# Clearing the unused rows of the key rings: zeros by DMA in place of memsets on GpSimd

## The chip, the cores and the metric

The kernel runs on the eight cores of one Trainium2 chip. Each core has the same inputs and works on its own 128 of the 1024 tokens; nothing passes between cores. Times are device microseconds of the slowest core. Three runs of the kernel before took 498.52, 499.8 and 500.21 us (median 499.8); one more was recorded by the hardware profiler. TensorE has its matmuls (PE) and its weight loads (PEld); DVE is VectorE, ACT is ScalarE, POOL is GpSimd, SP is SyncE, which issues most of the DMAs.

## What is computed

Two transformer blocks over one sequence of 1024 tokens of width 128 and a context of 6404 rows of width 128, with 16 heads of 8. Biases and the scale and shift from the condition vector are left out here:

```
x = x + mha(q, k, v of layer_norm(x)) @ self_o_w * gate_msa       # OWN:   1024 keys
x = x + mha(q of layer_norm(x), k, v of context) @ cross_o_w      # CROSS: 6404 keys
x = x + gelu(layer_norm(x) @ mlp_w1) @ mlp_w2 * gate_mlp
return x + mha(q of ada_ln(x), k, v of ada_ln(context)) @ Wp      # LAST:  6404 keys
```

mha is softmax attention: scores / sqrt(8), softmax over the keys, times the values.

## The kernel before

**The three attentions.** OWN, CROSS and LAST run one after the other. Each has 8 pairs of heads. For a pair, TensorE makes the scores once with the queries as weights, 512 keys at a time, for VectorE to take the maxima (an "event", L1070 and L806); the maxima are turned into three more rows of the queries; then it makes the scores again with the keys as weights (L1087), ScalarE takes the exponential (L622), and TensorE sums the values (L1107).

**The key rings.** Keys are split into three bf16 parts that together have the precision of float32. They go to DRAM (`k_parts`) and come back pair by pair into four ring buffers, `ring[0]` to `ring[3]`, each 128 rows (partitions) x 6528 columns of bf16. One half of a ring, rows 0 to 63, is for the first head of the pair, rows 64 to 127 for the second. Of each half the first 3 rows hold ones (for the maxima), the next 48 the parts of the keys (6 x 8), and the last 13 are unused: `ROWS_USED` is 51. Most matmuls take the 51 rows of a half alone. Only the first two pairs of CROSS and of LAST (`PADDED`) take all 128 rows, with queries that are zero in the other half; there the unused rows must hold finite numbers, which zeros are.

**Clearing, before.** GpSimd clears `padded`, then each ring in eight memsets (L503), 32 in all, with the ones column of the CROSS values between ring 0 and ring 1. Each raises `rows_cleared`. SP waits for a ring's eight (L402) before it loads its six rows of ones (`load_ones`, L404); the own pair goes into the ring behind that (`load_pair`, L388).

**The start, to where OWN begins.** TensorE projects the keys of two own chunks of 512, ScalarE takes them out of PSUM (L566, L574), VectorE splits each into three parts: subtract (L771), cast (L772), subtract (L773). Behind the second chunk's split VectorE splits the own queries (L786 to L789), which TensorE needs to place them (L1032). Then the first seven chunks of the context are projected, split and stored (GpSimd issues these stores, L527). The other six chunks follow beside OWN (`BESIDE`), split on GpSimd.

**The order on SP's queue.** Own stores, a piece of the transposed context (`load_ctx_t(2)`), ones and own pair for ring 0, 1, 2 and 3, `load_ctx_t(3)`, the rest of the weights, two context tiles of LAST (`load_nat`, 256 KB each), then own pairs 4 to 7. Pair p + 4 goes into pair p's ring and waits for its scores (`own_scored`).

**Names.** `HALF` is 64, `PARTS` 3, `SLOTS` 4, `CTX` 6404, `OWN` the own attention. TensorE waits for `pair_loaded` and, in OWN, for `ones_loaded` ahead of a pair's first event (L1055, L1058); ahead of CROSS pair 0 also for `pads_zeroed` (the 124 columns behind the last key, cleared after OWN at L458).

Of the kernel before, what the change touches and what calls it, by code (L numbers as in the profile page):

```python
# [27 lines left out]
F32 = mybir.dt.float32  # L28
# [3 lines left out]
P = 128  # L32
# [4 lines left out]
CTX = 6404  # L37
CHUNK = 512
TILES = CHUNK // P
CTX_TILES = -(-CTX // P)  # L40
SCALE = float(DH) ** -0.5
PARTS = 3
HALF = P // 2
ROWS_USED = PARTS + 6 * DH
# [3 lines left out]
SLOTS = 4  # L48
# [10 lines left out]
CUT = 10 * CHUNK  # L59
HEAD = 2  # L60
HEAD_AT = 4
PIECES = 8
PADDED = 2
IDLE = {"finish": 1, "heads": 4, "heads_t": 1, "turn": 8, "queries": 2, "place": 5, "first": 3, "maxima": 2}

# [83 lines left out]
def block_program(nc, a, out):  # L149
# [51 lines left out]
    with ExitStack() as ctx:  # L201
# [5 lines left out]
        def sem(name):  # L207
            if name not in sems:
                sems[name] = ctx.enter_context(nc.semaphore(name))
            return sems[name]  # L210
# [5 lines left out]
        ring = [sb(f"keys{i}", [P, CTX_TILES * P], BF16) for i in range(SLOTS)]  # L216
# [123 lines left out]
        def _(sp):  # L340
# [19 lines left out]
            def load_nat(c):  # L360

                sp.wait_ge(sem("normalised"), normed_before(c) - 1)
                s = sem(f"nat_loaded{c.index % 2}")
                sp.dma_start(nat[:, c.index % 2, 0:c.full, :],
                             a["ctx"][:, c.first // P:c.first // P + c.full, :]).then_inc(s, 16)
                if c.rows % P:
                    sp.dma_start(nat[0:c.rows % P, c.index % 2, c.full, :], a["ctx_rest"]).then_inc(s, 16)
# [31 lines left out]
            load_ctx_t(2)  # L399

            def load_ones(i):
                sp.wait_ge(sem("rows_cleared"), 1 + (i + 1) * PIECES)  # L402
                for half in range(2):
                    sp.dma_start(ring[i][HALF * half:HALF * half + PARTS, :].bitcast(F32), a["ones"]  # L404
                                 ).then_inc(sem(f"ones_loaded{i}"), 16)
# [8 lines left out]
            sp.dma_start(w[:, W_EARLY:, :], a["w"][:, W_EARLY:, :]).then_inc(sem("w_loaded"), 16)  # L414
            for c in chunks["last"][:HEAD]:
                load_nat(c)
            for p in range(SLOTS, PAIRS):
                load_pair(OWN, p)

# [25 lines left out]
        def _(pool):  # L445
# [51 lines left out]
            pool.wait_ge(sem("own_q_normed"), 1)  # L497
            ones_and_zeros(pool, OWN, 4)
            nc.gpsimd.memset(padded[:, :, :].bitcast(F32), 0.0).then_inc(sem("rows_cleared"), 1)
            wide_cols = CTX_TILES * P // PIECES  # L500
            for i, r in enumerate(ring):
                for k in range(PIECES):
                    nc.gpsimd.memset(r[:, k * wide_cols:(k + 1) * wide_cols].bitcast(F32), 0.0  # L503
                                     ).then_inc(sem("rows_cleared"), 1)
                if i == 0:
                    ones_and_zeros(pool, CROSS, 4)
            step = 0

            def split(c):
# [456 lines left out]
        def _(pe):  # L966
# [69 lines left out]
            def event(at, e):  # L1036
                what, p, chunks, half = at.events[e]
                bank, _ = at.maximum_bank(e)
                if e >= 2:

                    pe.wait_ge(sem(f"{at.name}_max_free"), e - 1)
                if what == "turn":
                    pe.wait_ge(sem(f"{at.name}_max_split"), p + 1)
                    for s in range(2):
                        last = nc.tensor.transpose(ps[HALF * s:HALF * s + PARTS, bank, 0:P // 2].bitcast(BF16),
                                                   max_parts[:, p % 2, s, :], ident16[:, :])
                    last.then_inc(sem(f"{at.name}_max_scored"), 1)
                    return
                n = PAIRS * at.index + p
                if p == 0 and (e == 0 or 4 <= e < 2 * ((at.chunks + 1) // 2) - 1):  # L1050
                    keep_busy(at, "maxima" if e else "first")
                late = at is CROSS and p < SLOTS
                if half == 0 and (CUT // CHUNK in chunks if late else 0 in chunks):

                    pe.wait_ge(sem(f"pair_loaded{n % SLOTS}"), 16 * 6 * (n // SLOTS + 1))  # L1055
                if chunks[0] == 0 and half == 0:
                    if at is OWN and p < SLOTS:
                        pe.wait_ge(sem(f"ones_loaded{p}"), 16 * 2)  # L1058
                    if late:
                        pe.wait_ge(sem(f"cut_loaded{p}"), 16 * 6)  # L1060

                    pe.wait_ge(sem(f"{at.name}_q_placed"), 1 + PLACED.index(next(g for g in PLACED if p in g)))
                    if at is CROSS and p == 0:
                        pe.wait_ge(sem("pads_zeroed"), SLOTS)
                for k, c in enumerate(chunks):
                    c0, width = c * CHUNK, at.chunk_width(c)
                    rows, q = rows_of(half), queries[at.name][rows_of(half), p, :]
                    if at is not OWN and p < PADDED:
                        rows, q = slice(0, P), padded[:, p, half * P:(half + 1) * P]
                    last = nc.tensor.matmul(ps[:, bank + k, 0:width], q,  # L1070
                                            ring[n % SLOTS][rows, at.ring_at + c0:at.ring_at + c0 + width],
                                            start=True, stop=True)
                last.then_inc(sem(f"{at.name}_max_scored"), 1)
# [226 lines left out]
```

## Time and profile before

| | |
|---|---|
| median of three runs | 499.8 us (498.52 to 500.21) |
| profiled execution | 498.41 us; spans of its cores 486.5 to 496.6 us |
| TensorE, matmuls | busy 435.5 us (88%) |
| TensorE, weight loads | 207.6 us (42%) |
| VectorE | 363.0 us (73%) |
| ScalarE | 304.7 us (61%) |
| GpSimd | 125.0 us (25%) |
| DMA | 42.72 MB, mean 86 GB/s |

A span goes from the first to the last instruction of a core; the time is that of the slowest core with what lies around its span. A row of a timeline gives the start, the duration, the engine, the line, the operation and its tiles, the number of instructions merged into the row, and in brackets how long the engine sat idle before it and what ended that. "Issue" there is time in which the engine waited for nothing that the profile shows. The granted clock (PEclk) is a share of 2.4 GHz, so 0.5 is 1.2 GHz.

### The profile page before, as it was taken

To read this page: it belongs to the slowest core of one execution; us is meant where nothing else is said; L and a number is where in the kernel's file an instruction comes from. 1 tells how busy PE (TensorE), PEld (TensorE's weight loads), DVE (VectorE), ACT (ScalarE), POOL (GpSimd) and SP (SyncE) were. 2 spreads that over 40 slices of the span, in tenths; PEclk is the share of its full clock that TensorE was granted. 3 is DMA by queue.
4 is the path that set the end of the run, shared out by engine and by line. 5 is a ranking of instruction groups with operands and counts; after the bars stand their busy time and mean duration, and the time that the engine had idled before them with its cause. 6 is when DMAs were issued, how large, how long until landed. Compare 5 with 4: busy or idle time off the path is not lost.

```text
span 496.6 us, 11481 instructions; the slowest of 8 cores (486.5 to 496.6 us)
## 1 busy us (share of the span) xinstructions
PE 435.5 (88%) x4644; PEld 207.6 (42%) x4644; DVE 363.0 (73%) x870; ACT 304.7 (61%) x385; POOL 125.0 (25%) x172
## 2 busy tenths in 40 slices
PE   5767699878999999999999898887999999999885
PEld 5455254334434444444444443432344444444432
DVE  5768758727999888888888700397999999999801
ACT  1627156633447878787877788222467777677684
POOL 3933054570422434444444321000000000000000
PEclk9879569999999999999999989997999999999989
DMA  7358954994305564828111106993052562400000
GB/s 199 114 155 172 230 132 110 167 218 81 106 2 89 89 119 88 128 83 141 33 44 34 34 33 95 137 140 46 1 83 47 74 98 44 62 2 3 1 1 7
DMA packets 16685, 42.72 MB, mean 86 GB/s; under 512 B 3756, under 2 KB 10032, under 8 KB 14944
## 3 DMA queue, kind: packets, MB, share of 16 engines
q1 hardware_dynamic: 15224, 37.06, 39.8%
q0 software_dynamic: 1408, 4.92, 3.6%
q8 instruction: 37, 0.61, 0.6%
q14 instruction: 16, 0.13, 0.1%
HBM read 31.28 MB, written 10.69 MB: 85 GB/s over the span
## 4 chain that ended last, share of the span: by engine, by line
PE 61%; DVE 27%; issue 4%; ACT 4%; POOL 2%; DMA 2%; SPq 0%; POOLq 0%; DVEq 0%; ACTq 0%
PE ps L1107 20%; DVE max_part L806 18%; PE ps L1070 16%; PE ps L1087 10%; PE ps L991 5%; PE ps L1001 4%; ACT probs L622 2%; DVE kp L772 2%; PE ps L973 2%; DMA w<-in_w 2%; PE ps L1118 1%; DVE kp L773 1%; DVE kr L771 1%; PE ps L1032 1%; PE ps L1008 1%
## 5 line engine op out<-in xcount | busy, mean ns | idle before, releaser
L806 DVE TENSOR_REDUCE max_part<-ps 128x1 f32<-128x512 f32 (+2 forms) x422 | 279.4, 698 | 44.8 <-PE ps L1070 41.4
L622 ACT ACTIVATE probs<-ps 128x1024 f32<-128x1024 f32 (+1 forms) x224 | 224.7, 1009 | 104.1 <-PE ps L1087 103.2
L1107 PE MATMUL ps<-probs,last_values 128*17 128x256 f32 x816 | 67.0, 395 | 2.2 <-ACT probs L622 1.6
L1107 PE MATMUL ps<-probs,cross_values 128*17 128x256 f32 x816 | 65.7, 387 | 1.4 <-ACT probs L622 1.3
L1087 PE MATMUL ps<-cross_queries,keys 51*128 51x128 bf16 x816 | 62.4, 220 | 0.2 <-DVE cross_queries L800 0.2
L1070 PE MATMUL ps<-keys,last_queries 51*128 51x512 bf16 (+1 forms) x156 | 57.3, 377 | 2.1 <-DVE max_part L806 2.0
L1070 PE MATMUL ps<-keys,cross_queries 51*128 51x512 bf16 (+1 forms) x156 | 53.9, 375 | 5.8 <-DVE max_part L806 2.3
L1087 PE MATMUL ps<-last_queries,keys 51*128 51x128 bf16 x816 | 54.0, 221 | 0.5 <-DVE last_queries L800 0.5
L471 POOL TENSOR_TENSOR rstd<-mv,minus_half 128x4 f32<-128x4 f32 (+2 forms) x19 | 17.3, 912 | 106.7 <-DVE mv L726 106.7
L1087 PEld LDWEIGHTS ps<-cross_queries,keys 51*128 51x128 bf16 x816 | 38.3, 94 | 10.6 <-issue 8.9
L1087 PEld LDWEIGHTS ps<-last_queries,keys 51*128 51x128 bf16 x816 | 36.4, 95 | 12.8 <-issue 9.8
L1070 PE MATMUL ps<-keys,padded_queries 128*128 128x512 bf16 (+1 forms) x104 | 35.9, 391 | 5.5 <-DVE max_part L806 3.1
L858 DVE TENSOR_REDUCE num<-ps 128x16 f32<-128x64 f32 x24 | 4.2, 215 | 48.4 <-PE ps L1118 48.4
L515 POOL TENSOR_TENSOR kr<-kf,kp 128x512 f32<-128x512 f32 (+1 forms) x19 | 21.0, 1104 | 60.6 <-ACT kp L574 60.6
L1070 PEld LDWEIGHTS ps<-keys,cross_queries 51*128 51x128 bf16 x156 | 14.5, 93 | 46.0 <-issue 23.6
L566 ACT ACTIVATE kf<-ps,cols 128x512 f32<-128x512 f32 (+1 forms) x28 | 18.9, 674 | 21.0 <-PE ps L991 19.2
L1070 PEld LDWEIGHTS ps<-keys,last_queries 51*128 51x128 bf16 x156 | 14.5, 93 | 39.6 <-DVE max_part L806 32.8
L1008 PE MATMUL ps<-place,ident 128*128 128x512 bf16 x94 | 26.0, 381 | 1.2 <-DVE max_part L806 0.7
L1107 PEld LDWEIGHTS ps<-probs,last_values 128*17 128x17 f32 x816 | 14.0, 96 | 24.1 <-issue 17.2
L1107 PEld LDWEIGHTS ps<-probs,cross_values 128*17 128x17 f32 x816 | 14.0, 95 | 22.4 <-issue 12.9
L519 POOL TENSOR_TENSOR kp<-kr,kp 128x512 bf16<-128x512 f32 (+1 forms) x19 | 21.0, 1105 | 1.5
L1070 PEld LDWEIGHTS ps<-keys,padded_queries 128*128 128x128 bf16 x104 | 9.6, 97 | 27.9 <-DVE max_part L806 19.5
(140 smaller groups left out, 478.8 us busy)
## 6 DMA issues: line engine op xcount, KB each, us to landing
keys<-last_k_parts SPq DMA_DIRECT2D x48, 200.1 KB, 9.1
keys<-cross_k_parts SPq DMA_DIRECT2D x24, 200.1 KB, 7.2
cross_k_parts<-kp POOLq DMA_DIRECT2D x12, 384.0 KB, 10.7
last_k_parts<-kp SPq DMA_DIRECT2D x12, 384.0 KB, 2.9
keys<-cross_k_parts SPq DMA_DIRECT2D x24, 160.0 KB, 12.5
nat<-in_ctx SPq DMA_DIRECT2D x12, 256.0 KB, 2.9
keys<-own_k_parts SPq DMA_DIRECT2D x48, 32.0 KB, 3.8
last_values<-in_ctx_t SPq DMA_DIRECT2D x1, 1024.0 KB, 7.9
```

The source lines that it names most:

```text
L471: nc.gpsimd.tensor_tensor(rstd[:, slot, 0:tiles], mv[:, slot, 0:tiles, 1], minus_half[:, 0:tiles], ALU.pow).then_inc(sem("roots"), 1)
L515: nc.gpsimd.tensor_tensor(kr[:, i, r], kf[:, i, r], parts(0), ALU.subtract).then_inc(sem("pool_split"), 1)
L519: nc.gpsimd.tensor_tensor(parts(2), kr[:, i, r], parts(1), ALU.subtract).then_inc(split_done(c)[0], 1)
L566: nc.scalar.activation(kf[:, c.index % 2, 0:c.rows], ps[:, banks(c)[1], 0:c.rows], ACT.Identity, bias=KEYS[c.at.name][1])
L622: nc.scalar.activation(probs[:, g % 2, :, 0:n, :].rearrange("p s t q -> p s (t q)"), src, ACT.Exp, scale=SCALE).then_inc(sem(f"{at.name}_e ...
L806: nc.vector.tensor_reduce(max_part[:, p % 2, half, k:k + 1], src.rearrange("p b n -> p (b n)"), AX_X, ALU.max).then_inc(sem(f"{at.name}_ma ...
L991: nc.tensor.matmul(ps[:, banks(c)[1], 0:c.rows], KEYS[c.at.name][0], source(c)[:, 0:c.rows], start=True, stop=True).then_inc(sem("keyed"), 1)
L1001: last = nc.tensor.matmul(ps[0:r, banks(c)[2], t * P:(t + 1) * P], source(c)[:, t * P:t * P + r], VALUES[c.at.name], start=True, stop=True)
L1008: nc.tensor.matmul(ps[:, M_BANK + 1, :], ident16[:, :], place[:, 0:2, 0:2, :].rearrange("p s j r -> p s (j r)"), start=True, stop=True)
L1070: last = nc.tensor.matmul(ps[:, bank + k, 0:width], q, ring[n % SLOTS][rows, at.ring_at + c0:at.ring_at + c0 + width], start=True, stop=True)
L1087: last = nc.tensor.matmul(ps[:, S_BANK + 2 * (g % 2) + half, n * P:(n + 1) * P], keys[rows_of(half), at.ring_at + t * P:at.ring_at + (t + ...
L1107: last = nc.tensor.matmul(ps[32 * n:32 * n + VW, O_BANK, 0:2 * P], values[at.name][:, t, p, :], probs[:, g % 2, :, n, :], start=(t < TILES ...
```

## The change

The 32 memsets go, and with them SP's waits for `rows_cleared` ahead of the ones; that semaphore now counts the clearing of `padded` alone. Eight DMAs on SP's queue write zeros from a new input into the 13 unused rows of each half of each ring, columns 0 to 6403. They stand behind the two context tiles of LAST and ahead of own pair 4. TensorE waits for all eight ahead of CROSS pair 0.

```
             def load_ones(i):
-                sp.wait_ge(sem("rows_cleared"), 1 + (i + 1) * PIECES)
                 for half in range(2):
...
             for c in chunks["last"][:HEAD]:
                 load_nat(c)
+            for r in ring:
+                for first in (ROWS_USED, HALF + ROWS_USED):
+                    sp.dma_start(r[first:first + HALF - ROWS_USED, 0:CTX].bitcast(F32), a["zeros"]).then_inc(sem("rows_zeroed"), 16)
             for p in range(SLOTS, PAIRS):
                 load_pair(OWN, p)
...
             nc.gpsimd.memset(padded[:, :, :].bitcast(F32), 0.0).then_inc(sem("rows_cleared"), 1)
-            wide_cols = CTX_TILES * P // PIECES
-            for i, r in enumerate(ring):
-                for k in range(PIECES):
-                    nc.gpsimd.memset(r[:, k * wide_cols:(k + 1) * wide_cols].bitcast(F32), 0.0
-                                     ).then_inc(sem("rows_cleared"), 1)
-                if i == 0:
-                    ones_and_zeros(pool, CROSS, 4)
+            ones_and_zeros(pool, CROSS, 4)
...
                     if at is CROSS and p == 0:
                         pe.wait_ge(sem("pads_zeroed"), SLOTS)
+                        pe.wait_ge(sem("rows_zeroed"), 16 * 2 * SLOTS)
...
     shared = {
+        "zeros": np.zeros((HALF - ROWS_USED, CTX // 2), np.float32),
```

GpSimd's instructions at the start, from the last root of the own tokens to the first stores of cross keys; `keys` is a ring. Before:

```order
L471 TENSOR_TENSOR rstd<-mv,minus_half 128x1 [waits variances]
L334 MEMSET own_values 128x64 [waits own_q_normed]
L499 MEMSET padded_queries 128x256
L503 MEMSET keys 128x408 x8
L329 MEMSET cross_values 128x136
L331 MEMSET cross_values 4x8 [waits pool]
L334 MEMSET cross_values 128x400
L503 MEMSET keys 128x408 x24
L527 DMA cross_k_parts<-kp 128x3x512 [waits keys_split] x7
```

Now:

```order
L472 TENSOR_TENSOR rstd<-mv,minus_half 128x1 [waits variances]
L333 MEMSET own_values 128x64 [waits own_q_normed]
L500 MEMSET padded_queries 128x256
L328 MEMSET cross_values 128x136
L330 MEMSET cross_values 4x8 [waits pool]
L333 MEMSET cross_values 128x400
L522 DMA cross_k_parts<-kp 128x3x512 [waits keys_split] x7
```

The two blocks of memsets of `keys` are gone, so the stores of cross keys are next behind three short memsets.

SP's queue from the last own pair of the first four to own pair 4 (`last_values` holds the transposed context at this time, `nat` the context tiles of LAST). Before:

```order
L404 DMA keys<-in_ones 3x3264 [waits rows_cleared]
L404 DMA keys<-in_ones 3x3264
L388 DMA keys<-own_k_parts 16x1024 x6
L348 DMA last_values<-in_ctx_t 128x1796
L414 DMA w<-in_w 128x1920
L364 DMA nat<-in_ctx 128x512 [waits normalised] x2
L388 DMA keys<-own_k_parts 16x1024 [waits own_scored]
```

Now:

```order
L402 DMA keys<-in_ones 3x3264 x2
L387 DMA keys<-own_k_parts 16x1024 x6
L347 DMA last_values<-in_ctx_t 128x1796
L412 DMA w<-in_w 128x1920
L363 DMA nat<-in_ctx 128x512 [waits normalised] x2
L417 DMA keys<-in_zeros 13x3202 x8
L387 DMA keys<-own_k_parts 16x1024 [waits own_scored]
```

The ones have no wait of their own any more, and the eight DMAs of zeros stand between the context tiles and own pair 4.

## Rows read from the trace of the kernel before

**Rows 1.** The page's chain that ended last: shares of the span, by line.

```profile
PE ps L1107 20%; DVE max_part L806 18%; PE ps L1070 16%; PE ps L1087 10%; PE ps L991 5%; PE ps L1001 4%; ACT probs L622 2%; DVE kp L772 2%; PE ps L973 2%; DMA w<-in_w 2%; PE ps L1118 1%; DVE kp L773 1%; DVE kr L771 1%; PE ps L1032 1%; PE ps L1008 1%
```

**Rows 2.** The chain in order of time, core 1: start us, us, what.

```profile
17.66 0.44 DVE kp L772
...
19.45 8.63 DVE kp L772
```

**Rows 3.** Timeline of GpSimd, core 1, at the start.

```profile
14.48 3.10 POOL L503 MEMSET keys<- 128x408 f32 x8
...
18.70 9.10 POOL L503 MEMSET keys<- 128x408 f32 x24
```

**Rows 4.** Timeline of VectorE and of TensorE, core 1.

```profile
16.94 0.69 DVE L771 TENSOR_TENSOR kr<-kf,kp 128x512 f32<-128x512 f32 x1 [2.87 <-ACT kp L574]
...
50.49 2.35 DVE L806 TENSOR_REDUCE max_part<-ps 128x1 f32<-128x1024 f32 x2
...
29.71 2.74 PE L1032 MATMUL ps<-qp,place 128*128 128x128 bf16 x24 [7.66 <-DVE qp L789]
...
73.20 0.39 PE L1070 MATMUL ps<-keys,own_queries 51*128 51x512 bf16 x1
...
80.05 0.66 PE L1118 MATMUL ps<-ident,sums 128*128 128x128 f32 x4
```

**Rows 5.** Timeline of VectorE and of GpSimd, core 4.

```profile
15.43 0.69 DVE L771 TENSOR_TENSOR kr<-kf,kp 128x512 f32<-128x512 f32 x1 [2.60 <-ACT kp L574]
...
18.00 0.68 DVE L772 CAST kp<-kr 128x512 bf16<-128x512 f32 x1
...
39.33 2.35 DVE L806 TENSOR_REDUCE max_part<-ps 128x1 f32<-128x1024 f32 x2
...
17.53 10.03 POOL L503 MEMSET keys<- 128x408 f32 x24
```

**Rows 6.** Spans and mean granted TensorE clock of cores.

```profile
core 1: 496.6 us, clock 0.947
...
core 3: 491.8 us, clock 0.961
core 4: 486.5 us, clock 0.964
```

**Rows 7.** Timeline of TensorE, core 4, from own pair 4's first event.

```profile
62.10 0.58 PE L1070 MATMUL ps<-keys,own_queries 51*128 51x512 bf16 x1 [3.38 <-issue]
...
71.57 0.66 PE L1118 MATMUL ps<-ident,sums 128*128 128x128 f32 x4
```

**Rows 8.** Timeline of SP's queue, core 4: issue of DMAs.

```profile
37.91 1.50 SPq L364 DMA_DIRECT2D nat<-in_ctx  x2
...
47.88 2.83 SPq L388 DMA_DIRECT2D keys<-own_k_parts  x6
...
50.28 0.42 SPq L388 DMA_DIRECT2D keys<-own_k_parts  x1
```

**Rows 9.** DMA issues, core 4, around these: KB each, median us to landing.

```profile
nat<-in_ctx SPq DMA_DIRECT2D x2, 256.0 KB, 21.4
...
keys<-own_k_parts SPq DMA_DIRECT2D x1, 32.0 KB, 11.7
```

**Rows 10.** DMA, core 4, 36 to 64 us: in 40 slices, and in all.

```profile
GB/s 338 194 239 146 158 105 152 212 214 148 164 226 283 294 329 233 343 345 173 241 213 233 222 169 98 157 162 180 200 256 340 196 132 85 70 15 38 345 193 0
DMA packets 1861, 5.49 MB, mean 196 GB/s; under 512 B 473, under 2 KB 473, under 8 KB 1852
```

**Rows 11.** DMA, core 1, 380 to 440 us: key loads of LAST alone.

```profile
GB/s 0 0 179 137 137 137 128 113 0 0 0 0 11 0 68 205 137 137 137 128 20 0 0 0 0 11 128 154 137 128 137 137 11 0 0 5 0 0 11 0
...
keys<-last_k_parts SPq DMA_DIRECT2D x18, 200.1 KB, 7.0
```

**Rows 12.** Stretches, core 4: us, busy of each engine, PEclk, DMA share, GB/s.

```profile
22.00:30.00 8.00, 8.00 (x52) 6.09 (x50) 4.65 (x12) 5.72 (x11) 7.33 (x16) 1.00 0.64 215
...
58.00:62.00 4.00, 0.73 (x7) 0.54 (x5) 0.96 (x6) 1.51 (x2) 2.86 (x4) 1.00 0.56 88
62.00:66.00 4.00, 3.90 (x20) 1.45 (x20) 1.38 (x2) 0.38 (x1) 0.00 (x0) 0.51 0.28 92
```

More of the change, by code:

```diff
@@ L61 @@
 HEAD_AT = 4
-PIECES = 8
 PADDED = 2
@@ L1287 @@
     shared = {
-        "x_all": x.reshape(-1, P, P).transpose(1, 0, 2), "w": w, "cols": cols, "rows": rows, "place": place, "ones": ones, "ctx_t": context.T,
+        "zeros": np.zeros((HALF - ROWS_USED, CTX // 2), np.float32), "x_all": x.reshape(-1, P, P).transpose(1, 0, 2), "w": w, "cols": cols, "rows": rows, "place": place, "ones": ones, "ctx_t": context.T,
         "ctx": context[:whole].reshape(-1, P, P).transpose(1, 0, 2), "ctx_rest": context[whole:],
```

## The prediction

> **What bounds the kernel now.** I read the spans of the cores first, then the chain of work that ended last, then the timelines of the first 110 us on two cores side by side, and last the DMA landings.
>
> The page's chain gives TensorE 61% and VectorE 27%, and one small cast of the start, L772, holds 2% of it [rows 1]. In order of time that cast is one instruction: on core 1, and on six others alike, it takes 8.6 us (8.63 from 19.45), where the same cast of the chunk before took 0.44 [rows 2]. It writes the second part of own chunk 1. GpSimd's timeline shows what runs meanwhile: 24 memsets of the rings, 9.10 us in one piece from 18.70, which end at 27.80, just ahead of the cast's end at 28.08 [rows 3]. The queries of the own attention stand behind the cast on VectorE, so TensorE sits idle for 7.66 us until 29.71 [rows 4].
>
> One core tells what a start without that stall is worth. On core 4 the memsets run as well (10.03 us), but the cast slipped in between them and took 0.68 us [rows 5]. Its first own maximum starts at 39.33, against 50.49 on core 1, 11.2 us earlier, of which 1.5 are its earlier first split (15.43 against 16.94) [rows 4, 5]. Core 4's span is 486.5 us, the others' 491.8 to 496.6 [rows 6]. The kernel's time is the slowest core's, so core 4 shows nothing in the metric today.
>
> Core 4 also shows what comes next. TensorE there waits 3.38 us, until 62.10, with the first maxima of own pair 4; this is no compute wait ("issue") [rows 7]. Pair 4's six loads are issued at 47.88 and the last of them at 50.28 [rows 8], and that one lands 11.7 us later, at 62.0 [rows 9]: it stands behind the two context tiles of the last attention, issued at 37.91, which take 21.4 us to land (59.3) [rows 8, 9]. On core 1 the same event starts at 73.20 with no wait [rows 4].
>
> **The change, part by part.**
>
> *Removed: 32 memsets on GpSimd.* The cast needs 0.44 us instead of 8.63, so 8.2 us leave the chain at 19.45 on seven cores. What is late next is the work before the own attention, and core 4 has it measured: first maximum 11.2 − 1.5 = 9.7 us earlier, more than 8.2, because TensorE doesn't fall idle for 7.66 us. Here a rule speaks against the gain. The Trainium skill (SBUF — State Buffer, "Who interferes with whom") says that a cast in VectorE's two-port mode and a GpSimd instruction exclude each other, for the length of one instruction. By it the cast would wait for one memset, 9.10 / 24 = 0.4 us, and there would be nothing to win; core 1's 8.63 disagrees, core 4's 0.68 would fit. I go by the seven cores.
>
> *Removed: SP's wait for the memsets ahead of each ring's ones.* Where VectorE isn't held up, those waits cost almost nothing: on core 4 SP is through with the pairs and issues the context tiles by 37.91 [rows 8]. I take 0.
>
> *Added: eight DMAs of zeros on SP, behind the context tiles and ahead of own pair 4.* Issue: eight at about 0.45 us, the pace of pair 4's six (2.83 us) [rows 8], are 3.6 us on SP, which then waits for TensorE's scores anyway (from 39.4 to 47.88 on core 4): 0. Data: 8 × 13 rows × 12,808 bytes = 1.33 MB, and whatever SP issues after them stands behind them. The next is own pair 4, which is already late on core 4. The price is how much later it lands:
> - lower bound: at the highest rate of a slice in the stretch 36 to 64 us on core 4, 345 GB/s [rows 10], 3.9 us; where the engines have room, 0;
> - key loads with rows of the same length (16 rows of 12.8 KB) run at 137 GB/s with nothing else about [rows 11]: 9.7 us;
> - upper bound: with 13 rows in flight for 16, 137 × 13/16 = 111 GB/s: 12.0 us.
>
> The zeros don't run alone: they follow the mix of weights, context and stores that moved at 196 GB/s in that stretch [rows 10], and engines that are through early begin with them while others still work off the context tiles (from 58 to 62 the engines were busy 0.56 of the time on core 4 [rows 12], so 1.8 us of room). 9.7 − 1.8 = 7.9; at 196 GB/s it is 6.8. I take 6.8, since two chunk stores that queued behind the memsets on GpSimd also move forward, into 22 to 30, where the DMA share was 0.64 [rows 12].
>
> *Added: one more wait on TensorE ahead of CROSS pair 0, for all zeros.* Own pair 4 stands behind the zeros in the same queue and is needed a half attention earlier than CROSS pair 0, so by then they have landed: 0.
>
> **The sum.** On core 1's clock pair 4 lands at 62.1 + 1.5 (its later start) − 0.2 (the cast, 0.44 for 0.68) + 6.8 = 70.2. Before, the event began at 73.20, so 3.0 us are won there. But a wait of some 10 us precedes it. On core 4 the granted clock went from 1.00 to 0.51, the lower of the two levels, after the wait of 3.38 us [rows 12], and from the event to the first finishing transposes (L1118) it took 71.57 − 62.10 = 9.47 us, against 80.05 − 73.20 = 6.85 on core 1 at the full clock [rows 4, 7]: 2.6 us go back. L1118 then comes at 70.2 + 9.47 = 79.7 against 80.05: −0.4 us. From there on I carry the difference to the end one to one (core 4's lead of 8.5 at L1118 is 10.1 at the end, so the tail may stretch or shrink it by 1.6). The profiled execution of before took 498.41 us, 1.4 below the median of the runs, 499.8; −0.4 makes 498.0 for such a run and 499.4 for the median. So the stall goes and nearly all of it comes back as a wait for own pair 4.
>
> **The rivals.**
>
> *B, the zeros hide.* They run in room that I count too small, or land out of pair 4's way. For it: DMA busy falls to 0.56 and then 0.28 from 58 us on [rows 12]. Against it: until 58 nothing is free, and pair 4's last part alone needed 11.7 us. Then pair 4 lands at 63.4 on core 1's clock, L1118 at 72.9: −7.2 us, 492.6. With core 4's whole lead, 10.1, it would be 489.7.
>
> *C, the zeros drag.* Thirteen rows of 12.8 KB at a time go no faster for each row than the key loads' sixteen: 12.0 us as above. Pair 4 lands at 75.4, L1118 at 84.9: +4.8 us, 504.6. The point from which this decides is a landing after 70.6 (80.05 − 9.47), that is zeros that cost over 7.2 us. For it: 137 GB/s is what such rows reach even alone. Against it: from 58 us on the engines aren't all busy [rows 12], so they don't begin the zeros together. A rule puts it here, too: the Trainium skill (SBUF — State Buffer, "Door 1: The DMA port swizzle") has four neighbouring partitions share a port of about 27 GB/s. Sixteen rows on five ports would reach 136 GB/s, and the trace agrees with 137; thirteen rows lie on four ports, by my estimate 109 GB/s and 12.2 us. The Trainium skill (DMA: Bandwidth & Descriptors, "Why a DMA increments its semaphore by 16 and not by 1") adds that 13 rows run on 13 engines, always the lowest; no run here shows it.
>
> *D, the change doesn't do what it says:* the cast is held by something other than the memsets. Against it stands that it ends 0.3 us after them; for it only that core 4 escaped. The start stays as it is and the zeros then queue where pair 4 has 4 us of slack: about 500.
>
> **How the numbers follow.** The forecast A has 0.44, B 0.26, C 0.25, D 0.05. A's own range is 496.5 to 502: the 6.8 us by 2 either way, and up to 2 more where the lower clock lasts longer on the slowest of eight cores. About 0.3%, 1.5 us, is what a measurement of this kernel can tell from no change, so faster is below 498.3 and slower above 501.3. Faster: all of B and 0.12 of A, 0.38. Same: 0.26 of A, 0.04 of C, 0.04 of D, 0.34. Slower: 0.06 of A, 0.21 of C, 0.01 of D, 0.28. The range leaves out half of B below and the end of C above: 493 to 504.5.
>
> **What would show it.** Right: on every core no L772 over 1 us; the first own maximum on core 1 near 40 us; then TensorE idle by 8 to 11 us ahead of pair 4's first maxima, with an own key load as what it waits for, and the lower clock behind it; the cross attention starting within 2 us of before. B shows as a wait under 4 us at pair 4, C as one over 12. Wrong in the first step would be a long L772 without memsets; wrong in the sum, another transfer that is late, such as the context for cross chunk 5 or the stores of its keys.

## The result, and the profile after

The changed kernel takes 504.3 us (median of 16 runs, 500.6 to 509.9) where the kernel before took 498.2 us in the 16 runs beside them. The ratio is 1.012, 95% interval 1.010 to 1.015: slower by about 6 us, where 499.4 was forecast. The profiled execution took 504.18 us.

The stall that the change was to remove is gone, on all eight cores. The timeline of VectorE on core 7, which is now the slowest, has the cast of own chunk 1 at its usual length and the first own maximum 9.8 us ahead of core 1 of before [rows 4]:

```profile
19.72 0.43 DVE L767 CAST kp<-kr 128x512 bf16<-128x512 f32 x1
...
40.67 2.35 DVE L801 TENSOR_REDUCE max_part<-ps 128x1 f32<-128x1024 f32 x2
```

On the other cores that maximum starts at 38.84 to 40.47 (core 1: 39.44). What took the stall's place is in the timeline of TensorE (L1066 is the event of L1070 before, L1114 the finishing transposes of L1118). Core 1:

```profile
69.54 0.58 PE L1066 MATMUL ps<-keys,own_queries 51*128 51x512 bf16 x1 [8.71 <-issue]
...
78.19 0.66 PE L1114 MATMUL ps<-ident,sums 128*128 128x128 f32 x4
```

Core 7:

```profile
74.74 0.58 PE L1066 MATMUL ps<-keys,own_queries 51*128 51x512 bf16 x1 [10.70 <-issue]
...
85.80 0.66 PE L1114 MATMUL ps<-ident,sums 128*128 128x128 f32 x4
```

The brackets are waits for own pair 4, the last of whose six loads lands at 69.45 us on core 1 and at 74.65 on core 7. In the median its loads now take 15.6 us to land on core 7, as the list of DMA issues has it for the stretch in which they are issued (KB each, median us to landing):

```profile
keys<-own_k_parts SPq DMA_DIRECT2D x6, 32.0 KB, 15.6
```

Here is what stands ahead of them, in SP's own timeline on core 7:

```profile
39.55 0.42 SPq L347 DMA_DIRECT2D last_values<-in_ctx_t  x1
40.02 0.45 SPq L412 DMA_DIRECT2D w<-in_w  x1
40.51 1.31 SPq L363 DMA_DIRECT2D nat<-in_ctx  x2
41.86 4.63 SPq L417 DMA_DIRECT2D keys<-in_zeros  x8
52.66 2.77 SPq L387 DMA_DIRECT2D keys<-own_k_parts  x6
```

And the page's chain of waits, which had the cast L772 in it before [rows 1], now has the loads of own keys:

```profile
PE ps L1103 19%; DVE max_part L801 17%; PE ps L1066 15%; PE ps L1083 10%; PE ps L986 5%; PE ps L996 4%; DMA keys<-own_k_parts 3%; ACT probs L617 2%; PE ps L968 2%; SPq L387 2%; DMA w<-in_w 2%; PE ps L1114 1%; PE ps L1003 1%; DMA own_k_parts<-kp 1%; PE ps L1040 1%
```

All cores, from the timelines and the transfer records of the trace ("late weights" is the end of the last transfer of the 960 KB issued just ahead of `nat`; the landing in the lists of issues is 0.6 to 1.0 us later):

| core of after | late weights have landed | pair 4's event (wait) | finishing transposes | span |
|---|---|---|---|---|
| 0 | 62.2 | 72.01 (11.24) | 83.04 | 499.6 |
| 1 | 57.8 | 69.54 (8.71) | 78.19 | 494.8 |
| 2 | 60.8 | 71.21 (8.03) | 82.31 | 500.6 |
| 3 | 56.8 | 67.96 (7.33) | 78.30 | 494.5 |
| 4 | 64.0 | 74.02 (10.90) | 83.13 | 501.7 |
| 5 | 62.5 | 72.16 (11.67) | 81.41 | 500.0 |
| 6 | 61.1 | 71.32 (11.15) | 81.47 | 499.4 |
| 7 | 66.0 | 74.74 (10.70) | 85.80 | 502.4 |

Before, the latest finishing transposes of the eight cores were at 80.14; now they are at 85.80, 5.7 us later, and the profiled time is 5.8 us longer (504.18 - 498.41). So the loss of the slowest core is there by L1114. Behind it that core takes as long as before: 496.6 - 80.05 = 416.6 us on core 1 of before [rows 4, 6], 502.4 - 85.80 = 416.6 on core 7 of after. Over all cores the rest takes 414.9 to 417.4 us in before and 416.2 to 418.6 in after, so it varies by 2 us or so from core to core.

The rest was to be told apart by experiments: how much of the landing at 74.7 the zeros cost, why the late weights landed at 66.0, and what the clock took.

### The profile page after: what moved, and what is told of

Read it like the earlier page. It is cut to its first block, busy times and chain, and to the rows that moved or that the text cites. A ratio compares the mean times of both kernels' runs of the same rounds, so it can differ in the third digit from the quotient of the medians.

```text
span 502.4 us, 11458 instructions; the slowest of 8 cores (494.5 to 502.4 us)
## 1 busy us (share of the span) xinstructions
PE 431.5 (86%) x4644; PEld 205.0 (41%) x4644; DVE 355.4 (71%) x870; ACT 304.8 (61%) x385; POOL 112.8 (22%) x140
## 4 chain that ended last, share of the span: by engine, by line
PE 58%; DVE 22%; issue 6%; DMA 5%; ACT 4%; SPq 2%; POOL 2%; POOLq 0%; DVEq 0%; ACTq 0%
PE ps L1103 19%; DVE max_part L801 17%; PE ps L1066 15%; PE ps L1083 10%; PE ps L986 5%; PE ps L996 4%; DMA keys<-own_k_parts 3%; ACT probs L617 2%; PE ps L968 2%; SPq L387 2%; DMA w<-in_w 2%; PE ps L1114 1%; PE ps L1003 1%; DMA own_k_parts<-kp 1%; PE ps L1040 1%
## 5 line engine op out<-in xcount | busy, mean ns | idle before, releaser
L1103 PE MATMUL ps<-probs,last_values 128*17 128x256 f32 x816 | 65.8, 389 | 2.2 <-ACT probs L617 1.6
L1066 PE MATMUL ps<-keys,last_queries 51*128 51x512 bf16 (+1 forms) x156 | 57.3, 377 | 2.1 <-DVE max_part L801 2.0
L1066 PE MATMUL ps<-keys,cross_queries 51*128 51x512 bf16 (+1 forms) x156 | 53.8, 374 | 5.8 <-DVE max_part L801 2.3
L1083 PEld LDWEIGHTS ps<-cross_queries,keys 51*128 51x128 bf16 x816 | 38.4, 94 | 12.2 <-issue 10.5
L1066 PE MATMUL ps<-keys,padded_queries 128*128 128x512 bf16 (+1 forms) x104 | 36.0, 392 | 5.5 <-DVE max_part L801 3.1
L1066 PEld LDWEIGHTS ps<-keys,cross_queries 51*128 51x128 bf16 x156 | 14.5, 93 | 46.0 <-issue 23.6
L1066 PEld LDWEIGHTS ps<-keys,last_queries 51*128 51x128 bf16 x156 | 14.4, 93 | 39.6 <-DVE max_part L801 32.8
L1066 PE MATMUL ps<-keys,own_queries 51*128 51x512 bf16 x32 | 13.8, 458 | 19.5 <-issue 11.7
L1103 PEld LDWEIGHTS ps<-probs,cross_values 128*17 128x17 f32 x816 | 14.0, 95 | 22.3 <-issue 13.1
## 6 DMA issues: line engine op xcount, KB each, us to landing
cross_k_parts<-kp POOLq DMA_DIRECT2D x12, 384.0 KB, 12.3
```

The lines of the kernel that those rows point to most:

```text
L1066: last = nc.tensor.matmul(ps[:, bank + k, 0:width], q, ring[n % SLOTS][rows, at.ring_at + c0:at.ring_at + c0 + width], start=True, stop=True)
L1083: last = nc.tensor.matmul(ps[:, S_BANK + 2 * (g % 2) + half, n * P:(n + 1) * P], keys[rows_of(half), at.ring_at + t * P:at.ring_at + (t + ...
L1103: last = nc.tensor.matmul(ps[32 * n:32 * n + VW, O_BANK, 0:2 * P], values[at.name][:, t, p, :], probs[:, g % 2, :, n, :], start=(t < TILES ...
```

## Experiments

Ratios go against the kernel before, run beside the variants on the same chip. Its median was 498.2 us on the chip of e1 to e4, 500.9 on that of e5 to e8 and 503.0 on that of e9 to e11, so the ratios are to be compared and not the times.

| run | stall | zeros | late weights | ratio (95%) |
|---|---|---|---|---|
| after | gone | ahead of pair 4 | ahead | 1.012 (1.010 to 1.015) |
| e1 | gone | behind pair 7 | ahead | 0.993 (0.990 to 0.997) |
| e2 | there | ahead of pair 4 | ahead | 1.032 (1.027 to 1.037) |
| e3 | gone | none | ahead | 0.993 (0.990 to 0.997) |
| e4 | gone | first of all | ahead | 1.004 (1.000 to 1.008) |
| e5 | gone | behind pair 7 | behind pair 7 | 0.980 (0.975 to 0.984) |
| e6, 32 idle matmuls | gone | ahead of pair 4 | ahead | 1.008 (1.004 to 1.012) |
| e7 | gone | half and half | ahead | 1.000 (0.996 to 1.004) |
| e8 | gone | ahead of pair 4 | behind pair 7 | 1.000 (0.997 to 1.004) |
| e9 | gone | none, memsets stay | ahead | 0.994 (0.990 to 0.999) |
| e10 | gone | none, memsets stay | behind pair 7 | 0.985 (0.979 to 0.990) |
| e11, 52 idle matmuls | gone | ahead of pair 4 | ahead | 1.006 (1.003 to 1.009) |

**e1: the zeros out of pair 4's way.**

```
             for c in chunks["last"][:HEAD]:
                 load_nat(c)
+            for p in range(SLOTS, PAIRS):
+                load_pair(OWN, p)
             for r in ring:
...
-            for p in range(SLOTS, PAIRS):
-                load_pair(OWN, p)
```

> The kernel after, with the eight zero loads issued behind own pair 7 instead of ahead of own pair 4. Theory Z (the zeros cost pair 4 about 6.4 us, the time that pair 4's landing stands behind that of the context tiles on core 7 of after, and the rest of the lateness was there without them): the context tiles land as late as in after (66 to 68 on the worst core), pair 4 right behind them, the first maxima of pair 4 start 5 to 7 us earlier than in after (64 to 68), wait 3 to 6 us for it, the lower clock lasts less long, and the time is 504.3 - 6.4 - 1 to 2 = 496 to 497, just below before's 498.2. Theory B (the start on eight cores at once fills the DMA engines, the zeros hardly matter): pair 4 at 69 or later all the same, 502 to 504. Theory S (the zeros also slow what stands ahead of them): the late weights land at 57 to 59 on all cores as on core 4 of before, pair 4's event at 61 to 63, time 490 to 493.

0.993. The late weights land at 56.9 to 63.9, as late as in after, and pair 4 right behind them. Timeline of TensorE, core 4:

```profile
63.70 0.58 PE L1066 MATMUL ps<-keys,own_queries 51*128 51x512 bf16 x1 [3.39 <-issue]
72.75 0.66 PE L1114 MATMUL ps<-ident,sums 128*128 128x128 f32 x4
```

Theory Z holds, B and S fall. From the landing of the late weights to pair 4's event it is 3.2 to 4.0 us on the five cores that wait for pair 4 here (by 0.6 to 3.4 us; mean 3.5), 8.7 to 11.7 in after (mean 10.2): the zeros cost 6.7 us. The other three don't wait for pair 4, because they waited for own pair 2 before, by 4.9 to 7.9 us (core 3, which waits for pair 4 as well, by 4.2). Core 5 has

```profile
52.41 0.58 PE L1066 MATMUL ps<-keys,own_queries 51*128 51x512 bf16 x1 [5.49 <-DMA keys<-own_k_parts]
...
73.03 0.66 PE L1114 MATMUL ps<-ident,sums 128*128 128x128 f32 x4
```

The prediction didn't have that wait; core 4 of before has none.

**e2: both, the memsets and the zeros.** The kernel before with the eight loads and TensorE's wait for them added.

> Before with the eight zero loads added where after has them; the memsets and with them the long cast stay. Theory Z: pair 4 lands about 6.4 us later than in before, at 68 to 70 where its event starts at 73.2, so nobody waits: 498 to 499, no change from before; on the core whose cast escapes the stall, pair 4 would be waited for. Theory B: no change either, since the queue is no fuller than before by what counts. Theory S' (the zeros cost time wherever they stand, by the transfers that they slow): 502 to 505.

1.032, the slowest of all: all three theories missed. S' alone had a loss, but 514.6 us are far beyond its 505. With the stall SP issues its queue some 8 us later as well, so the zeros start at 60.6 to 67.3 on the stalled cores and end at 73.1 to 79.1. Core 6, VectorE:

```profile
19.53 8.63 DVE L775 CAST kp<-kr 128x512 bf16<-128x512 f32 x1
```

and TensorE, whose wait for pair 4 comes on top (L1122 are the finishing transposes):

```profile
81.47 0.58 PE L1074 MATMUL ps<-keys,own_queries 51*128 51x512 bf16 x1 [10.98 <-issue]
...
91.90 0.66 PE L1122 MATMUL ps<-ident,sums 128*128 128x128 f32 x4
```

So the zeros cost time with and without the stall. The slack that I gave pair 4 on a stalled core (4 us, in rival D) was no slack against loads that take 10.8 to 14.7 us there from the first row to the last and begin behind a queue that is itself later. On cores 0 and 3 the cast escaped (0.68 us), as on core 4 of before; that is used below.

**e3: neither.** The rings are cleared in the same 32 pieces, nine of them early on GpSimd (`EARLY_PIECES`), eight there at the old place (up to `POOL_PIECES`, 17) and fifteen on ScalarE, ahead of the modulations, as a copy times zero.

```
+            pool.wait_ge(sem("silu_ready"), 1)
+            clear(range(EARLY_PIECES))
...
+            clear(range(EARLY_PIECES, POOL_PIECES))
...
+            for n in range(POOL_PIECES, SLOTS * PIECES):
+                i, k = n // PIECES, n % PIECES
+                nc.scalar.activation(ring[i][:, k * WIDE:(k + 1) * WIDE].bitcast(F32),
+                                     ident[:, 0:1].broadcast_to([P, WIDE // 2]), ACT.Copy, scale=0.0
+                                     ).then_inc(sem("pieces_blank"), 1)
```

> Before with the ring clears made at another time (nine pieces on GpSimd and fifteen on ScalarE early, eight on GpSimd at the old place) and no zero loads: neither the long cast nor the zeros. No part of the result is left out. Theory Z: first own maximum at 39 to 42 as in after, pair 4 waited for by 3 to 6 us from 62 to 68, time 495 to 497 (as the kernel with the zeros behind pair 7, less what those cost later). Theory B: the early start alone spoils the loads: pair 4 at 69 or later, 502 to 504. If the gain of the cast were itself worth nothing (the tail gives it back): 498 with pair 4 in time.

0.993, just as e1; pair 4 is waited for at 64.21 and 64.47 on two cores, pair 2 on the others. So zeros behind pair 7 cost nothing that the intervals can tell, and the removed stall is worth 0.7% by itself, some 3 us: its 10 us come back but for that, with no zeros about.

**e4: the zeros early.** The eight loads right behind the broadcast rows, at 7.4 us.

> The kernel after, with the eight zero loads issued as early as SP can, right behind the broadcast rows at some 7.5 us, where the DMA share of after is 0.17 to 0.35 between 15 and 22 us. Theory Z: 1.33 MB at 110 to 137 GB/s are 10 to 12 us from about 14 us on; they take the idle 15 to 22 and may hold the own chunk stores (issued at 19) by up to 6 us: first own maximum at 39 to 46, pair 4 at 62 to 68, time 494 to 500. Theory B: no better than after, 502 to 504.

1.004, or 501.7 us: outside Z's 494 to 500, and just under B's 502 to 504. The zeros run from 13 to 16 us on and take 11.3 to 15.1 us. I had the own stores as what they would hold up. They are late (landed at 46.7 us on core 3, 22.8 in after), but what TensorE waits for on the slow cores is a piece of the transposed context, `load_ctx_t(2)`, which lands later still, and the own attention stands behind it. Core 3:

```profile
49.21 2.07 PE L986 MATMUL ps<-last_values,w 128*128 128x512 f32 x2 [17.44 <-DMA last_values<-in_ctx_t]
```

How fast the zeros go by themselves no run shows, since something always moves beside them. On core 1 here the 104 rows of 12,808 bytes take from 13.33 to 25.64 us, 1.33 MB in 12.3 us or 108 GB/s, of 206 GB/s in all. The least beside them is in e1, behind pair 7: 12.4 us on cores 2 and 4, 108 of 141 GB/s; core 6 there has 127 of 167 GB/s, 10.5 us. A row takes 1.11 us (median) on core 1 here, and about 0.5 in the fastest tenth of after. The Trainium skill (SBUF — State Buffer, "Door 1: The DMA port swizzle") gives the four ports on which thirteen neighbouring rows lie about 27 GB/s each. The 12.2 us that the prediction estimated from it are near the 10.5 to 12.4 of e1, but 10.5 is under them, so for the eight loads together they are no floor.

**e5: the late weights behind pair 7 too.** They are first needed by the heads product behind OWN. Against e1:

```
-            sp.dma_start(w[:, W_EARLY:, :], a["w"][:, W_EARLY:, :]).then_inc(sem("w_loaded"), 16)
             for c in chunks["last"][:HEAD]:
                 load_nat(c)
             for p in range(SLOTS, PAIRS):
                 load_pair(OWN, p)
+            sp.dma_start(w[:, W_EARLY:, :], a["w"][:, W_EARLY:, :]).then_inc(sem("w_loaded"), 16)
             for r in ring:
```

> The kernel with the zeros behind own pair 7, with the late weights (960 KB, first needed by the heads product behind the own attention) moved behind pair 7 too, ahead of the zeros. Theory Z: what pair 4 then stands behind is the context tiles alone, it lands about 5 us earlier than in the kernel with the zeros behind pair 7 (63.7 to 66.1 there on the four cores that waited for it), so nobody waits for pair 4; waits at own pair 2 (4 to 8 us on some cores) stay: 492 to 494. Rival L: weights and zeros behind pair 7 push the cross keys back, and the heads product or the cross attention waits: 496 to 500.

0.980: 2% faster than before, 3.2% faster than after, the lowest ratio here. Z's 492 to 494 were counted from 498.2, which makes 0.988 to 0.992, so the gain is larger than Z had it. No core waits for pair 4. Its loads on core 7 take 2.4 us to land, the row that had 15.6 in after:

```profile
keys<-own_k_parts SPq DMA_DIRECT2D x6, 32.0 KB, 2.4
```

The waits at own pair 2 stay, 3.8 to 7.8 us on six cores, though zeros and late weights now stand behind pair 7. Rival L falls.

**e6 and e11: the clock.** Idle matmuls stand where TensorE waits for pair 4; pair 4's own scores overwrite what they leave. `FILL` is 32 in e6 and 52 in e11.

```
                 n = PAIRS * at.index + p
+                if at is OWN and p == SLOTS and chunks[0] == 0 and half == 0:
+                    for _ in range(FILL):
+                        nc.tensor.matmul(ps[:, bank, :], ident16[:, :], place[:, 0:2, 0:2, :].rearrange("p s j r -> p s (j r)"),
+                                         start=True, stop=True)
```

> The kernel after, with 32 idle 128x512 matmuls on TensorE ahead of own pair 4's first maxima, some 8.6 us at the full clock, in the place of the idle wait; their results are overwritten. Theory C (part of the loss is the clock that drops in the wait): the event of pair 4 stays at 68 to 75, but from there to the first finishing transposes it takes 7 to 8 us rather than the 8.7 to 11.1 of after: 2 to 3.5 us won, 501 to 502. Rival K (that stretch is long because pairs 5 to 7 are late or other engines lag): 504 to 505.5.

1.008, with an interval that overlaps that of after. The 32 took 7.07 us, where 8.6 were forecast, left 3.4 to 7.7 us of idle time, and the clock fell behind that as in after. Table by stretch, core 6 of e6 (us, PE busy, granted clock, DMA share, GB/s):

```profile
70.00:74.00 4.00, 1.86 (x9) 1.00 0.29 97
74.00:78.00 4.00, 2.75 (x19) 0.67 0.01 5
78.00:82.00 4.00, 4.00 (x22) 0.50 0.21 51
```

From event to transposes it took 9.1 to 11.0 us, so e6 was inconclusive and e11 followed:

> The kernel after with 52 instead of 32 idle matmuls ahead of pair 4's first maxima: 32 took 7.07 us and left 3.4 to 7.7 us of idle time, behind which the granted clock still fell, so that run told nothing of the clock. 52 are 11.5 us, as long as the waits of after (7.3 to 11.7). Theory C: pair 4's event at 70 to 76, the granted clock stays at 1.00, and from the event to the first finishing transposes it takes 6.9 to 7.5 us, against a mean of 10.1 in after: 3 us less, 0.3 to 0.6% under after's 1.0124, that is 1.006 to 1.009. Rival K: still 9 to 11 us there with the clock at 1.00, 1.012 to 1.016.

Core 0 of e11, TensorE:

```profile
64.94 11.39 PE L1048 MATMUL ps<-place,ident 128*128 128x512 bf16 x52
76.26 0.39 PE L1071 MATMUL ps<-keys,own_queries 51*128 51x512 bf16 x1
...
83.10 0.66 PE L1119 MATMUL ps<-ident,sums 128*128 128x128 f32 x4
```

The same core by stretch, columns as above:

```profile
74.00:78.00 4.00, 4.00 (x30) 1.00 0.00 0
78.00:82.00 4.00, 3.79 (x31) 1.00 0.32 50
```

At the full clock the stretch takes 83.10 - 76.26 = 6.84 us, on seven of the eight cores alike (6.85 in before [rows 4]). After has 8.65 to 11.10 there, mean 10.09, 11.06 on core 7, with the clock at 0.50. Core 7 of after by stretch:

```profile
74.00:78.00 4.00, 3.26 (x19) 0.50 0.00 1
78.00:82.00 4.00, 4.00 (x23) 0.50 0.20 51
```

So the lower clock behind the wait costs 3.2 us in the mean and 4.2 on the slowest core. A later event could also have given late pairs time to land, which would be rival K's reading; core 7 of e11 speaks against that, where the event waits for pair 4 as in after, and the stretch still takes 80.79 - 73.95 = 6.84 us:

```profile
73.95 0.39 PE L1071 MATMUL ps<-keys,own_queries 51*128 51x512 bf16 x1 [1.70 <-DMA keys<-own_k_parts]
...
80.79 0.66 PE L1119 MATMUL ps<-ident,sums 128*128 128x128 f32 x4
```

Rival K falls. The kernel gains less than the 3.2 us (1.006 against 1.012, intervals that just don't touch). 52 matmuls outlast the wait on six cores, and in the two profiled executions the latest finishing transposes are nearly level (85.45 and 85.80), so where the gain of the timed runs comes from isn't shown.

**e7 and e8: the price of the zeros by their bytes, and by what is ahead of them.** e7 has rings 0 and 1 zeroed ahead of pair 4, rings 2 and 3 behind pair 7; e8 is after with the one line of the late weights behind pair 7.

> The kernel after with four of the eight zero loads behind own pair 7, four where after has them. Theory Z (the zeros cost in proportion to their bytes, 6.6 us for eight by the distance from the late weights' landing to pair 4's event, 10.1 in after against 3.5 with the zeros behind pair 7): 6.8 us from the weights' landing to the event, time half way between 504.3 and 495.2: 499 to 501. Rival T (a fixed cost of the thirteen-row loads, or all free once the last engine is through): 495 to 497 or 503 to 504.

1.000. From the weights' landing to the event it is 5.0 to 6.5 us on the seven cores that wait there, mean 5.9: half the zeros cost 2.3, all of them 6.7. Theory Z had 6.8 for that distance, above all seven, so this is not a price in proportion to bytes. The time lies between e1 and after (0.993, 1.000, 1.012); its second step is the larger too, but by less than the intervals can tell.

> The kernel after, zeros at its place, but the late weights (960 KB) behind own pair 7. Theory Z (what counts is all that stands ahead of pair 4, the mix moving at 170 to 200 GB/s on eight cores): pair 4's event 4.8 to 5.6 us earlier than in after, at 63 to 70, the time 504.3 - 5 - 1 = 498 to 499.5, level with before. Rival P (the zeros' thirteen engines set the landing whatever stands ahead): 502 to 505.

1.000, level with before as Z had it, but not by Z's way: with 960 KB less ahead of pair 4 the event is only 2.0 us earlier in the mean (69.6 against 71.6), not 5, and 3.5 on the slowest core (71.19 against 74.74). The time still fell by 1.2%, about as much as the same step took off without zeros in the way (1.3%, e1 to e5).

Both runs fit one reading. The first rows of the zeros start while the backlog ahead still lands (52 to 57 us in after, 55 to 57 in e7, 50 to 54 in e8), and pair 4's event follows the last row ahead of it by 1.8 to 2.0 us in the mean of each of the three. From first to last row all of them need 12.4 to 17.0 us in after and 13.1 to 16.9 in e8, and half of them still 9.4 to 15.4 in e7. What of that lies beside the backlog is free, and with a shorter backlog less of it is.

**e9 and e10: the memsets stay, the cast goes.** VectorE writes the second part of a split by a subtraction instead of a cast, for the own chunks, the own queries and two cross chunks; in e10 the late weights are behind pair 7 too. The split of keys, with that of the own queries changed in the same way:

```
...
                 link(nc.vector.tensor_tensor(r, f, parts(0), ALU.subtract))
-                link(nc.vector.tensor_copy(parts(1), r))
+                if no_cast:
+                    link(nc.vector.tensor_tensor(parts(1), f, parts(0), ALU.subtract))
+                else:
+                    link(nc.vector.tensor_copy(parts(1), r))
...
```

> Before, memsets and all, with one edit on VectorE: in the splits of the two own chunks, of the first two cross chunks and of the own queries the second part is written by a subtraction of its own (0.69 us, 0.34 for the queries) instead of a cast of the remainder (0.44). No zero loads. If only the cast is held by the memsets, the stall is gone on all cores with GpSimd as busy as before; if another instruction is held in its place, the long one appears there and the time stays at 498. Where the start is early on all cores, two readings of why the late weights land at 56.8 to 66.0 in after and at 57.7 on core 4 of before, which alone started early: theory A (eight cores that start early at once slow each other's transfers): the weights land at 60 to 63 on most cores as in the kernel with the zeros behind pair 7, time 494 to 496. Rival G (in after GpSimd is free sooner, so its stores of the cross keys go ahead of the loads): the weights land at 57 to 59 on all cores, the event of pair 4 at 61 to 62, 489 to 492.

0.994. On core 1 GpSimd's 24 memsets run from 18.23 to 27.34, and VectorE works beside them (L773 is the new subtraction):

```profile
19.46 0.69 DVE L773 TENSOR_TENSOR kp<-kf,kp 128x512 bf16<-128x512 f32 x1
20.18 0.69 DVE L776 TENSOR_TENSOR kp<-kr,kp 128x512 bf16<-128x512 f32 x1
20.79 0.34 DVE L790 SCALAR_TENSOR_TENSOR qr<-ps,cols,qp 128x128 f32<-128x128 f32 x1
```

So it was the cast alone that the memsets held. The Trainium skill (SBUF — State Buffer, "Who interferes with whom") says that a cast can take the port pair that VectorE shares with GpSimd, and that a subtraction of two SBUF inputs isn't in the way of a GpSimd instruction that only writes; the trace agrees with both. With GpSimd as busy as in before the late weights land at 60.6 to 65.5, past theory A's 60 to 63 on seven cores: rival G falls, an early GpSimd is not what makes them late.

> The same with the late weights behind own pair 7. Theory Z: nothing but the context stands ahead of pair 4, no core waits for it, and no zeros follow: as the kernel with weights and zeros behind pair 7 (0.980 of before) or 1 to 2 us less, since the cross keys stand behind 1.33 MB less: 0.976 to 0.980 of before. If that kernel's zeros were hidden in full: the same 0.980.

0.985, level with e5 within the intervals; that no zeros follow brings nothing that these runs can tell. Two cores wait for pair 4, by 1.7 and 1.0 us (3 and 6), where none was to.

**e12: before once more, for its profile.** Do early cores hinder each other?

> Before, unchanged, for one more profile: a core whose cast escapes the memsets starts its own attention some 10 us ahead of the cores that don't. Theory A (cores that start early together slow each other): an escaped core's late weights land at 57 to 59.5 and its ctx tiles behind them, as on core 4 of the first profile (57.7) and cores 0 and 3 of the kernel with memsets and zeros (58.3 both), where all eight cores start early 62.9 was the median of 56. Rival E (an early core is simply one with an early first split; company does nothing): an escaped core lands where the 56 cores' line puts its first split (19.7 + 2.61 times the split's start, so 59.9 for 15.43), with their scatter of 2.0. If no core escapes, nothing is told apart.

Three cores escaped, 1, 5 and 6. The late weights took, from issue to landing, 18.4 us on core 5 (its last transfer ended at 55.6). The list of DMA issues of that core:

```profile
w<-in_w SPq DMA_DIRECT2D x1, 960.0 KB, 18.4
```

and of core 7 of after:

```profile
w<-in_w SPq DMA_DIRECT2D x1, 960.0 KB, 26.5
```

Over all runs there are now six cores that started early while most others were stalled (before, core 4; e2, cores 0 and 3; e12). Their late weights landed at 55.6 to 58.3. Of the 56 cores in the seven kernels where all start early and the weights stand ahead of pair 4 (after, e1, e3, e6, e7, e9, e11) three landed so early; the median is 62.9. Two things are in that difference. A core that starts 1 us later lands them some 2.6 us later (the line through the 56: 19.7 + 2.61 times the start of its first split, scatter 2.0). And the six lie 1.5 to 4.5 us below that line, 3.4 in the mean. The three of e12 came at 55.6 to 57.6, where rival E had 60 to 62: theory A fits better, but it is not shown. The executions differ among themselves as well: the means of the seven lie from 1.6 us below the line (e1) to 1.8 above it (e6), those of the three with escaped cores 2.3 (before) to 4.0 below it (e12), and they ran on several chips. On the chip of e1 to e4 the two escaped cores of e2 lie 2.9 us below the line and the sixteen cores of e1 and e3 1.3. What the cores would share is not settled either. Each of the six had a neighbour in number (0 and 1, 2 and 3, ...) that was stalled, so the neighbour alone would explain it as well as all seven. The Trainium skill (HBM Reference, "Specifications (TRN2)") has two cores share a domain of HBM, with some 358 GB/s each; the 181 to 219 GB/s that a core moves in the mean from 42 to 62 us in these seven kernels lie under that, so no run shows that this is the limit.

## Why the prediction was wrong

**The stall: right.** No L767 takes over 1 us, core 1's first own maximum starts at 39.44 (near 40 was forecast), and the memsets were the cause (e3, e9).

**Waits and issues counted at nothing: right.** SP issues `nat` at 38.4 to 40.6 (37.91 on core 4 of before [rows 8]), the zeros' issue, 4.63 us on core 7 for the 3.6 reckoned, is over before pair 4 is due, and all zeros have landed by 73.2, long before CROSS starts at 112.7 and later. That start was to be within 2 us of before: on core 1 it is 1.9 us earlier (112.66 against 114.54), on the slowest core 5.7 later (120.29 against 114.62).

**The price of the zeros, 6.8 us: the number is right (6.7), by luck in part.** I took the mix's 196 GB/s. In fact the zeros go at no more than the rate on which rival C was built, 78 to 108 GB/s in after, and take 12.4 to 17.0 us; but 3 to 10 us of that lie beside the late weights, where I had counted 1.8 us of room. The two errors cancel.

**The base: wrong, and this is the step that failed.** Pair 4's landing without zeros was taken from core 4 of before, 62.1 [rows 7], and moved 1:1 with the later start, to 63.4. The late weights landed at 57.7 on that core, so this was to say 59.0 (57.7 + 1.5 - 0.2) in the terms of the table above. Core 4 was the one early core of its execution. With all eight cores early, the weights landed at 56.8 to 66.0, and at 56.9 to 63.9 with the zeros out of the way (e1), so this lateness is not the zeros' doing; and a later start counts some 2.6 times, not once. How much of it is the company of other early cores stays open (e12). On core 1, on whose clock I had worked, the error is small: event at 69.54 for a forecast of 70.2, transposes at 78.19 for 79.7. But the time is that of the slowest core. On core 7 the weights landed 7.0 us later than assumed (66.0 - 59.0), and the distance from there to the event was 2.5 shorter (8.7 against 62.1 - 57.7 + 6.8 = 11.2): 74.74, 4.5 us late.

**The clock: right in kind, too small for that core.** I had 9.47 us from event to transposes, after a wait of 3.4 us on one core. After waits of 7.3 to 11.7 it is 10.09 in the mean and 11.06 on core 7, 1.6 more; e11 shows that it is the clock. Together 4.5 + 1.6 = 6.1 us, 85.80 where 79.7 was forecast; the tail then carried it to the end one to one, as assumed. For "the slowest of eight" I had allowed 2 us.

**The rivals.** C has the number, 504.6, and nearly its landing and transposes (75.4 and 84.9; 74.74 and 85.80 on core 7), but its price of 12.0 us didn't come about: half of what C put on the zeros was in the backlog ahead of them and in the clock. Its sign, a wait over 12 us, didn't show either (11.67 at the most). The range's upper end, 504.5, just holds the time. B falls with the waits (7.3 us at the least, where it had under 4), D with the cast.

**What was not seen at all:** the waits at own pair 2, 3.6 and 3.8 us on cores 7 and 4 of after and up to 7.9 in e1. What makes pair 2 late isn't shown. It stands ahead of the late weights and the zeros on SP's queue, and in e5, with both behind pair 7, the waits stay.

## What to carry to other kernels

A core that runs ahead of the others shows what the engines would do without a stall, not what its transfers would do when every core runs ahead: move its compute times over, and give its landings a wide range, for the slowest core (here the eight were 9 us apart). A load that few partitions receive may go far below the rate of the mix around it (here 78 to 108 GB/s in after, where the mix on core 4 of before moved at 196); put it behind whatever is due soon, and look what else of the queue can go there: moving 960 KB of weights that nobody needs yet brought 1.3% more than moving the zeros alone. And waits as long as these (7.3 to 11.7 us) cost twice, once in themselves and again in the lower clock behind them (3.2 us in the mean).

## What the runs showed of the hardware

- One form of an instruction decides whether VectorE is held: the cast took 8.63 us behind 24 memsets, a subtraction that writes the same numbers 0.69 us beside them (e9). Which cores are caught varies: one of eight cores escaped in before, two in e2, three in e12.
- A row of 12,808 bytes takes about 0.5 us (median) with under two other rows of zeros in flight (after), and 1.07 to 1.55 us, the medians of the cores, in e1 and e4, where most rows have ten or more beside them.
- An idle time of 3.4 us behind 7 us of idle matmuls was followed by a granted clock of 0.50 (e6, core 6), and one of 2.2 us in e1 (core 3, event at 66.13) by a granted clock of 0.50 from 70 to 78 us and transposes 10.9 us after the event. After 1.4 us in e1 (core 1) they came in 8.4, after 1.7 us in e11 (core 7) in 6.84 with the clock at 1.00, so here the idle time alone doesn't tell which it will be.
